# First round of the expert attention: routing placed by batch ahead of and among the first maxima, choice in the second round, output bias on GpSimd, ones by transfer

### What does this kernel compute?

```python
h = x @ rW1.T + rb1                                   # 256 -> 128
h = relu((h - mu) * rsqrt(var + LN_EPS) * ln_g + ln_b)
probs = softmax(h @ rW2.T + rb2)                      # 8 experts
tp, ti = top_k(probs, 2); tp = tp / tp.sum(-1, keepdims=True)
gates = moveaxis((one_hot(ti, 8) * tp[..., None]).sum(-2), -1, 0)
for qw, kw, vw, ow, ob, g (and biases) of each expert:
    p = softmax((x @ qw.T + qb) (x @ kw.T + kb).T * scale)   # by head
    o = (p @ (x @ vw.T + vb)) @ ow.T + ob
    acc = acc + o * g[..., None]
x = x + acc                                           # x itself enters layer-normed
```

### What was edited?

Hidden layer and normalising go, batch by batch, ahead of the first pair's second projections; the turning goes ahead of the second pair's first projection read-out; the logits go batch by batch before the maxima 1 to 4 of pair 0 and are read before its maximum 6. Two projections of pair 1 and the value projections of pair 0 move behind the maxima 2, 5, 8 and 10. The choice goes, in six pieces, among the maxima of pair 1. The gates are no longer turned and the bias matmuls fall away; instead GpSimd multiplies the output bias, replicated over the partitions, by the pair's gates and adds it to x ahead of every pair's first norm. The rows of ones are copied by four transfers from the value buffer that VectorE has filled with ones, and the logits and what the choice needs get tiles of their own.

```diff
-ROUTE_BEFORE = {("project", 0, 2, 0): [("route_hidden", None, b) for b in range(B)],
-                ("maxima", 0, 0): [("route_norm", None, None)] + [("route_turn", None, b) for b in range(B)]
-                + [("route_logits", None, None)] + [("route_pick", None, i) for i in range(PICKS)]}
+ROUTE_BEFORE = {("project", 0, 2, 0): [("route_hidden", None, b) for b in range(B)] + [("route_norm", None, b) for b in range(B)],
+                ("project_taken", 1, 0): [("route_turn", None, b) for b in range(B)],
+                ("maxima", 0, 6): [("route_read", None, None)]}
 for b in range(B):
-    ROUTE_BEFORE["maxima", 0, 2 + b] = [("route_gates", None, b)]
-for j in range(T // 2):
-    ROUTE_BEFORE["maxima", 0, 6 + 2 * j] = [("route_bias", None, j)]
+    ROUTE_BEFORE["maxima", 0, 1 + b] = [("route_logits", None, b)]
+for i in range(PICKS):
+    ROUTE_BEFORE["maxima", 1, 2 + 4 * i] = [("route_pick", None, i)]
+FIRST_AFTER = {("maxima", 0, 2): ("project", 1, 0), ("maxima", 0, 5): ("project", 1, 1),
+               ("maxima", 0, 8): ("project_v", 0, 0), ("maxima", 0, 10): ("project_v", 0, 1)}
 def round_steps(n):
+    all_steps = [(kind, n + ahead, *arg) for kind, ahead, *arg in PLAN if 0 <= n + ahead < PAIRS]
     steps = []
-    for kind, ahead, *arg in PLAN:
-        step = (kind, n + ahead, *arg)
-        if 0 <= n + ahead < PAIRS:
-            steps += ROUTE_BEFORE.get(step, []) + [step]
+    for step in all_steps:
+        if step[:3] in FIRST_AFTER.values():
+            continue
+        steps += ROUTE_BEFORE.get(step, []) + [step]
+        if step in FIRST_AFTER:
+            steps += [s for s in all_steps if s[:3] == FIRST_AFTER[step]]
     return steps
...
-        r_h, r_hT, r_gT, small = [prob[:, k, :, :].rearrange("p a n -> p (a n)") for k in range(TB)]
-        r_h, r_gT = by(r_h, R1), r_gT[0:E, :]
-        widths = (KC * R1, R1 + E, 2 + E, D, T * E, T * E, T * E, 2 * T * E, T)
-        r_w1, r_rows, r_cols, r_ob, r_lg, r_pr, r_cand, r_pick, r_one = [
-            small[:, sum(widths[:i]):sum(widths[:i + 1])] for i in range(len(widths))]
+        r_h, r_hT, small = [prob[:, k, :, :].rearrange("p a n -> p (a n)") for k in range(3)]
+        r_h = by(r_h, R1)
+        widths = (KC * R1, R1 + E, 2 + E)
+        r_w1, r_rows, r_cols = [small[:, sum(widths[:i]):sum(widths[:i + 1])] for i in range(len(widths))]
+        widths = (T * E, T * E, T * E, 2 * T * E, T)
+        choice = sc.sb("choice", [P, sum(widths)])
+        ob = sc.sb("ob", [P, E, D])
+        gated = sc.sb("gated", [P, TB, D])
+        r_lg, r_pr, r_cand, r_pick, r_one = [choice[:, sum(widths[:i]):sum(widths[:i + 1])] for i in range(len(widths))]
         r_w1, r_lg, r_pr, r_cand = by(r_w1, R1), by(r_lg, E), by(r_pr, E), by(r_cand, E)
...
                 r.wait(low_ready, project_count, m, 2 * c + 1)
-                if m < 2 and c == 0:
-
-                    sp.wait_ge(k_ones, m + 1)
...
             def move_max(r, m, c):
+                if m == 0 and c == 0:
+                    sp.dma_start(ob[:], io["ob"]).then_inc(ob_in, 16)
...
             for out, src in r_loads:
                 sp.dma_start(out, src).then_inc(r_loaded, 16)
+            sp.wait_ge(v_ones, 2)
+            for i in range(2):
+                for half in range(2):
+                    row = HALF * half + SPLIT_ROWS
+                    sp.dma_start(ks[i][row:row + 2, :, :].bitcast(F32), vs[1][4 * half:4 * half + 4]).then_inc(k_ones, 16)
             Rounds(sp, {"move_max": move_max, "move_split": move_split, "move_out": move_out, "load_qk": load_qk,
                         "keep": keep, "spread": spread})
...
-            def route_logits(r, _, a):
-                route_free("route_logits", a)
-                pe.wait_ge(r_relu, B)
-                for k in range(T):
-                    last = nc.tensor.matmul(route_bank("route_logits", a)[:, k * E:(k + 1) * E],
+            def route_logits(r, _, b):
+                if b == 0:
+                    route_free("route_logits", b)
+                pe.wait_ge(r_relu, b + 1)
+                for k in range(b * TB, (b + 1) * TB):
+                    last = nc.tensor.matmul(route_bank("route_logits", 0)[:, k * E:(k + 1) * E],
                                             r_hT[:, k * P:(k + 1) * P], r_cols[:, 2:2 + E], start=True, stop=True)
                 last.then_inc(r_made, 1)
-            def route_gates(r, _, b):
-                route_free("route_gates", b)
-                pe.wait_ge(r_gates, 1)
-                for i in range(TB):
-                    last = nc.tensor.transpose(route_bank("route_gates", b)[0:E, i * P:(i + 1) * P],
-                                               t.gates[:, :, b * TB + i], t.ident)
-                last.then_inc(r_made, 1)
-
-            def route_bias(r, _, j):
-                route_free("route_bias", j)
-
-                pe.wait_ge(r_turned, 2 * j // TB + 1)
-                for i in range(2):
-                    k = 2 * j + i
-                    last = nc.tensor.matmul(route_bank("route_bias", j)[:, i * D:(i + 1) * D], r_gT[:, k * P:(k + 1) * P],
-                                            r_ob[0:E, :], start=True, stop=True)
-                last.then_inc(r_made, 1)
...
                 if (kind, m, a) == ROUTE_OVER:
-                    pe.wait_ge(r_bias, T // 2)
+                    pe.wait_ge(r_logits, 1)
...
                     r.wait(max_moved[a // (STEPS // KC)], max_moved_count, m)
+                if m == 0 and a == 0:
+                    pe.wait_ge(k_ones, 64)
...
         @block.scalar
         def _(act):
-            def route_norm(r, _, a):
-                for b in range(B):
-                    tiles = slice(b * TB, (b + 1) * TB)
-                    act.wait_ge(r_var, b + 1)
-                    nc.scalar.activation(t.std[:, tiles], t.mv[:, tiles, 1], ACT.Sqrt, bias=t.eps).then_inc(r_std, 1)
+            def route_norm(r, _, b):
+                tiles = slice(b * TB, (b + 1) * TB)
+                act.wait_ge(r_var, b + 1)
+                nc.scalar.activation(t.std[:, tiles], t.mv[:, tiles, 1], ACT.Sqrt, bias=t.eps).then_inc(r_std, 1)
             def route_turn(r, _, b):
...
-                    act.wait_ge(r_bias, T // 2)
+                    act.wait_ge(r_logits, 1)
                 if p == 0:
...
                 if m < 2:
                     act.wait_ge(v_ones, m + 1)
+                if m == 1 and half == 0:
+
+                    act.wait_ge(k_ones, 64)
...
             def added_up(r, m, half):
                 if m == 0 and half == 0:
-
-                    dve.wait_ge(r_bias, T // 2)
+                    dve.wait_ge(r_gates, 1)
+                r.wait(biased, lambda m: m + 1, m)
                 r.wait(misc_made, misc_count, m, "add", half)
                 for tile in range(2):
                     k = (m % B) * TB + 2 * half + tile
                     last = nc.vector.bn_aggr(t.mv[:, k, :], t.stats[:, k, :])
                 last.then_inc(r_var, 1)
-            def route_norm(r, _, a):
-
-                dve.wait_ge(r_std, B)
-                step(nc.vector.reciprocal(t.rstd[:], t.std[:]))
-                for k in range(T):
+            def route_norm(r, _, b):
+                tiles = slice(b * TB, (b + 1) * TB)
+                dve.wait_ge(r_std, b + 1)
+                nc.vector.reciprocal(t.rstd[:, tiles], t.std[:, tiles]).then_inc(r_inverse, 1)
+                dve.wait_ge(r_inverse, b + 1)
+                for k in range(b * TB, (b + 1) * TB):
                     last = nc.vector.tensor_scalar(r_h[:, k, :], r_h[:, k, :], t.mv[:, k, 0:1], t.rstd[:, k:k + 1],
                                                    ALU.subtract, ALU.mult)
-                    if k % TB == TB - 1:
-                        last.then_inc(r_normed, 1)
+                last.then_inc(r_normed, 1)
+
+            def route_read(r, _, a):
+                dve.wait_ge(r_made, ROUTE_AT["route_logits", B - 1] + 1)
+                nc.vector.tensor_tensor(r_lg, by(route_bank("route_logits", 0)[:, 0:T * E], E),
+                                        bcast(r_rows[:, R1:R1 + E], 1, T), ALU.add).then_inc(r_logits, 1)
...
             def route_pick(r, _, i):
                 if i == 0:
-                    dve.wait_ge(r_made, ROUTE_AT["route_logits", None] + 1)
-                    nc.vector.tensor_tensor(r_lg, by(route_bank("route_logits", None)[:, 0:T * E], E),
-                                            bcast(r_rows[:, R1:R1 + E], 1, T), ALU.add).then_inc(r_logits, 1)
                     dve.wait_ge(r_logits, 1)
                     step(nc.vector.tensor_reduce(r_one, r_lg, AX.X, ALU.max))
                     nc.vector.tensor_tensor(r_lg, r_lg, bcast(r_one, 2, E), ALU.subtract).then_inc(r_centred, 1)
...
-            def route_bias(r, _, j):
-                dve.wait_ge(r_made, ROUTE_AT["route_bias", j] + 1)
-                xs = t.x[:, 2 * j:2 * j + 2, :]
-                nc.vector.tensor_tensor(xs, xs, by(route_bank("route_bias", j), D), ALU.add).then_inc(r_bias, 1)
-
```

(53 more changed lines are left out.)

### What does the profiler show before the change?

One profiled execution on the slowest core, in us unless ns is written; L12 is line 12 of the kernel. 1 busy time (PEld: TensorE's weight loads), 2 busy tenths in 40 slices (PEclk: granted clock), 3 DMA queues, 4 the chain that ended last, 5 costly groups with the idle time before them and its releaser, 6 DMA issues. The chain is left out here.

```text
span 2319.7 us, 33463 instructions
## 1 busy us (share of the span) xinstructions
PE 2187.0 (94%) x12756; PEld 1162.6 (50%) x12756; DVE 1618.1 (70%) x2078; ACT 1437.2 (62%) x1770; POOL 496.6 (21%) x448
## 2 busy tenths in 40 slices
PE   6987899999999999999999999999999999387999
PEld 3675444444444444444444444444444433266887
DVE  6654677777777777777777777777777774475432
ACT  2432167777777777777777777777777768245542
POOL 2413102222222222222222222222223220022000
PEclk9987699999999999999999999999999999697999
DMA  2002013222222222232222222222322220100000
GB/s 71 1 19 86 28 55 108 78 77 90 91 88 88 94 78 80 93 102 80 76 85 94 92 87 94 78 77 92 105 81 76 81 78 26 67 1 1 10 10 19
DMA packets 99680, 158.65 MB, mean 68 GB/s; under 512 B 27448, under 2 KB 27840, under 8 KB 99136
## 3 DMA queue, kind: packets, MB, share of 16 engines
q1 hardware_dynamic: 99520, 156.50, 19.7%
HBM read 32.70 MB, written 3.15 MB: 15 GB/s over the span
## 5 line engine op out<-in xcount | busy, mean ns | idle before, releaser
L1226 DVE TENSOR_REDUCE experts_nmx<-ps 128x2 f32<-128x1024 f32 x1024 | 1229.1, 1223 | 377.2 <-PE ps L1066 377.0
L1182 ACT ACTIVATE experts_prob<-ps 128x1024 f32<-128x1024 f32 x1024 | 1019.5, 1024 | 361.5 <-PE ps L1078 358.1
L1094 PE MATMUL ps<-experts_prob,experts_vs 128*32 128x512 f32 x4096 | 542.9, 608 | 2.0 <-ACT experts_out_sb L1215 1.0
L1066 PE MATMUL ps<-experts_ks,experts_qs 48*128 48x512 f32 x2048 | 449.4, 446 | 8.4 <-DVE experts_nmx L1226 6.3
L1078 PE MATMUL ps<-experts_qs,experts_ks 50*128 50x512 f32 x2048 | 444.9, 441 | 9.5 <-DVE experts_nmx L1226 4.4
L1078 PEld LDWEIGHTS ps<-experts_qs,experts_ks 50*128 50x128 f32 x2048 | 192.8, 185 | 291.0 <-issue 169.1
L1066 PEld LDWEIGHTS ps<-experts_ks,experts_qs 48*128 48x128 f32 x2048 | 196.0, 189 | 273.2 <-issue 124.4
L1114 PE MATMUL ps<-main_xnT,expert_weights_wqk 128*128 128x256 f32 x1024 | 271.0, 404 | 8.0 <-ACT experts_raw L1191 6.9
L1358 POOL TENSOR_TENSOR experts_parts<-experts_raw,experts_parts 128x512 fp32r<-128x512 f32 x128 | 163.6, 1280 | 513.2 <-PE ps L1078 513.2
L1114 PEld LDWEIGHTS ps<-main_xnT,expert_weights_wqk 128*128 128x128 f32 x1024 | 185.9, 194 | 82.9 <-issue 43.6
L1366 POOL TENSOR_TENSOR experts_nd<-experts_nd 128x512 f32<-128x512 f32 x64 | 81.9, 1280 | 550.1 <-DMA experts_nd<-kept 547.7
(11 more groups left out here) (179 smaller groups left out, 1501.7 us busy)
## 6 DMA issues: line engine op xcount, KB each, us to landing
experts_qs<-experts_parts SPq DMA_DIRECT2D x384, 128.0 KB, 2.8
experts_ks<-experts_parts SPq DMA_DIRECT2D x384, 128.0 KB, 2.8
experts_nd<-experts_out_sb SPq DMA_DIRECT2D x128, 128.0 KB
experts_nd<-kept SPq DMA_DIRECT2D x128, 128.0 KB
expert_weights_wqk<-in_e_qk SPq DMA_DIRECT2D x8, 514.0 KB, 4.2
experts_qs<-experts_nm SPq DMA_DIRECT2D x256, 8.0 KB
main_x<-in_x SPq DMA_DIRECT2D x4, 512.0 KB, 6.5
expert_weights_wv<-in_e_v SPq DMA_DIRECT2D x8, 256.0 KB, 4.1
```

What stands on the lines that cost most here:

```text
L1066: last = nc.tensor.matmul(pair_of("maxima", m, a)[:, j, :], qs[m % 2][rows, slot, q * P:(q + 1) * P], ks[m % 2][rows, slot, :], start=True ...
L1094: last = nc.tensor.matmul(OUT[32 * j:32 * (j + 1), :], vs[m % 2][:, k, G4 * g + j, :, :].rearrange("p d a -> p (d a)"), prob[:, k, j, :], ...
L1182: nc.scalar.activation(prob[:, k, 2 * p:2 * p + 2, :], pair_of("attend", m, a), ACT.Exp, scale=DH ** -0.5)\
L1226: nc.vector.tensor_reduce(nmx[:, q, :, slot], pair_of("maxima", m, a), AX.X, ALU.max, negate=True)\
```

### How fast was the old version?

| what | value |
|---|---|
| time, median of 3 runs | 2320.51 us (2319.66 to 2321.2) |
| the profiled execution's own time | 2321.51 us |
| its span in the trace | 2319.7 us |
| mean granted TensorE clock | 0.957 |
| busy TensorE / VectorE / ScalarE / GpSimd | 2187.0 (94%) / 1618.1 (70%) / 1437.2 (62%) / 496.6 (21%) us |
| idle of VectorE before the maxima (L1226), ended by TensorE | 377.0 us |

### What was predicted before the run?

The prediction took a chain through the routing, with TensorE at its lower clock, to bound the first rounds. An earlier start of 28 us less 4 for the choice, some 24 us, gave 2295 us, range 2282 to 2309.

### What happened to the run time?

Faster: a run takes 1.4% less time than it did.

The kernel after takes 2286.78 us (median of four runs, 2284.45 to 2288.97) against 2320.09 us (2318.89 to 2321.2) of the kernel before: a ratio of 0.9856 with a 95% interval of 0.9839 to 0.9873, or 33 us less. Beside a second set of runs, in which the kernel before took 2315.11 us, the same kernel took 2286.76 us, a ratio of 0.9880 (0.9860 to 0.9901), or 28 us less. The profiled execution took 2284.45 us, the fastest of its four, with a span of 2282.7 us.

The account below looks back on a forecast made before the run.

Parts of the forecast that it names:

- The sum: Whole kernel: 28 us gained at the first maximum less 4 for the choice, some 24 us, giving 2295 us.
- the clock rose sooner: First rounds: a sooner rise of TensorE's clock may add a few us to the gain of some 24.
- The earlier start: First round: pair 0's first maximum comes near 199 us instead of 226.8, an estimate 28 us earlier.
- the transfers would set the new start: First round: normalising and turning go under the wait for the transfers, so the first maximum should come near 199 us.
- the 3 us counted for the memsets: Before the first maximum: memsets taken off GpSimd free the first transfers some 3 us earlier, counted inside the 199.
- The stretch from the first to the sixteenth maximum: First round: loses bias matmuls and gate turns, takes in other work; at the lower clock about 40 us again.
- four projections and two value projections: First-round stretch: this work, which ran before it, and the logits are taken in; about 40 us remains the estimate.
- The choice among the maxima: Second round: the choice falls among VectorE's maxima and costs perhaps half of its 7.8 us, counted as 4.
- half of the choice is hidden: Second round: only perhaps half of the choice's 7.8 us costs time, since VectorE has idle time there.
- The output bias on GpSimd: Steady rounds: scaling and adding the bias costs GpSimd some 6 us per pair, which the rounds should hide.
- a wait of 7.94 us: Steady rounds: GpSimd waits 7.94 us for a transfer behind the first norm, so the bias should be hidden.
- The way to the other side: Steady rounds: later norm delays output transfers and evacuation; at 1.5 us in each of 32 rounds, 2344 us; slower 0.08.

### Why was the prediction right, and where its terms were off?

**Main cause.** The kernel became 28 to 33 us faster because pair 0's maxima start some 30 us earlier. The routing's normalising and turning now run while the first queries and keys are moved, so that VectorE takes the first maximum 15.9 us after ScalarE has begun to read out pair 0's second projection (the read-out, below) instead of 45.8, and the choice no longer stands ahead of it. With the output bias alone moved to GpSimd and the old order kept, the first maximum stayed at 45.1 us and the kernel took 2306.4 us: 9.5 us less than before by the ratio of 0.9959. The rest of the change, in the main the order, brings the other 18 us of the 28 measured on the same scale (0.9880 against 0.9959); that is a difference of two kernels, as the order without the moved bias was not run. Of those, about 8 come from moving four projection steps behind the first maxima: with these put back ahead of them the kernel took 2295.0 us, the first maximum coming 7.3 us later.

**The sum.** The forecast was 28 us for the earlier start less 4 for the choice, 24 in all, with a few more if the clock rose sooner. The first profile of the change gives 29.9 us for the start, 9.8 for the shorter stretch behind it, 4.3 lost in the second round and 1.2 in all the rounds behind, 34 in all. So the forecast lay 4 to 9 us short of the 28 to 33 measured, mostly in the one term that it had set to nothing, the stretch.

**The earlier start (28 us forecast): right.** Against the read-out it is 29.9 us; a further 1.5 us of the lead in the profiled traces was there when the experts' stage began and is not the change's. That the transfers would set the new start was only half right: with the memsets of the ones put back on GpSimd the parts arrived 1.9 us later and the first maximum 0.3 us later, because the turns of the routing keep TensorE almost as long. Of the 3 us counted for the memsets, next to nothing reached the first maximum.

**The stretch from the first to the sixteenth maximum (forecast to stay at 40 us): the term that was mis-sized.** The step took the clock of the old trace, 0.50 to 0.61 in windows of 20 us between 200 and 280 us, over to the new order. It measured 30.4 us in the profile of the change, 33.4 in a second profile of the same kernel, and 36.5 in a variant whose first rounds do the same work but whose clock was 0.50 from 196 to 212 us; in the profile with 30.4 us it was 0.92 and 0.87 in those 16 us. Over the whole stretch the mean clocks were 0.90, 0.81 and 0.73, and TensorE's 120 matmuls took 26.2, 29.3 and 32.3 us, with 4.1 us of idle time each; before, the mean was 0.59. A straight line through the three gives some 41 us at 0.59, an estimate: at the clock that the forecast assumed its 40 us were about right, and the clock is what it had wrong, though it named a sooner rise as possible. The work it took as new was overstated: of its four projections and two value projections, two and one stood in the stretch before as well (from 244.3, 251.2 and 233.8 us).

Before, TensorE waited 4.6 us for ScalarE, and the clock fell to 0.50 at 198 us:

```profile
199.99 3.78 PE L1114 MATMUL ps<-main_xnT,expert_weights_wqk 128*128 128x256 f32 x8 [4.61 <-ACT experts_raw L1191]
```

After, it goes from turns to scores without a pause of a microsecond there. The Trainium skill, in "TensorE: Matmul & The Clock Gate", Part 1, says that the throttled state is the default and that activity lifts it; the trace agrees at the gap before and its 0.50, but with the bias left out the clock was 0.50 between 196 and 204 us although TensorE was busy in all of these 8 us.

**The choice among the maxima (4 us forecast as a loss): about right in size, not shown in kind.** The lead over the kernel before falls from 41.1 us at the sixteenth maximum to 36.7 at the third output; 2.7 of it go between the first and the third output, where the last three pieces of the choice stand between VectorE's maxima. That these pieces alone are to blame was read from the trace and not tested. That half of the choice is hidden is not shown: against the kernel with the bias alone moved, whose choice stayed in the first round, the stretch from the 32nd maximum to the third output is 5.8 us longer (50.5 against 44.7) and VectorE is busy 6.2 us longer in it, but TensorE's clock is lower there too (0.85 against 0.93), and the two were not told apart.

**The output bias on GpSimd (hidden, some 6 us a pair): right, for another reason than given.** It measured 6.0 us. The forecast looked at a wait of 7.94 us for the parts' transfers and took it to follow the pair's first norm; it follows the second, and behind the first GpSimd had no wait. The bias in fact falls into the longer wait, ahead of the first norm, for the reciprocal sums: between 700 and 1,700 us of the spans its mean was 15.8 us before (300.9 us in 19 times) and 9.6 us after (172.9 us in 18). Leaving the bias out altogether gave 2290.0 us, no gain. The way to the other side, 1.5 us lost in each of 32 rounds, did not come: the rounds take 53.2 us before and after, and the lead shrinks by 1.2 us from the third output to the last.

### What carries over to other kernels?

In a pipelined kernel, look at what stands ahead of the first use of the engine that paces the rounds: whatever does not feed that first use can go under the transfers it waits for, or behind it, and the time saved at the start is carried to the end where all rounds are of fixed length (here 35.5 of the 41.1 us at the sixteenth maximum). In an engine that works in order, a step that must wait for another engine's read-out should not stand ahead of steps whose operands are ready. A side computation moved to an idle engine was free here because the trace shows a wait longer than it directly ahead of that engine's next duty, 15.8 us against 6.0.

### What did the runs show of the hardware that was not expected?

The granted clock of TensorE is not fixed by the kernel alone. Executions of the same TensorE work in the first round had it fall to 0.50 at 196, between 198 and 199, or at about 203 us, for 17, 10 and 3 us, and the same stretch took 36.5, 33.4 and 30.4 us; the last two are one and the same kernel. The Trainium skill ("TensorE: Matmul & The Clock Gate", Part 1) says of the ramp at a kernel's start that it differs from run to run of one kernel; the two profiles of the kernel after, 0.92 and 0.65 between 196 and 204 us, show the like for a dip in the middle. The clock also stayed at 0.50 from 244 to 276 us in the kernel before, although TensorE was busy for 30.4 of those 32 us. Four idle matmuls in TensorE's pauses just ahead of the dip did not keep it away (0.63 against 0.65 between 196 and 204 us). A difference of some 3 us between two single traces of this kernel is therefore no evidence for a cause.

Adding two tiles of 1,024 columns took GpSimd 2.37 us, and scaling 256 columns by one number per partition 0.92 us; VectorE's 1,024 maxima took 1,223 ns each before and after, so GpSimd's additional 186 us did not slow them.
